# A tile's first weights copied by VectorE instead of loaded by DMA, and two indirect DMAs under way instead of three

## The chip, the cores and the metric

The kernel runs on one core of a Trainium2 chip. The metric is the device time of one execution in microseconds (us); lower is better. TensorE is PE in the rows, VectorE is DVE, ScalarE is ACT, GpSimd is POOL and SyncE is SP; a small q behind a name is that engine's sequencer or queue.

## What is computed

The input is 32 sequences of 256 tokens, 8192 tokens of 128 channels. The block is x + 0.5 FFN(LN(x)), then x + attention(LN(x)), then again x + 0.5 FFN(LN(x)), all in fp32. The FFN is a mixture of 8 experts with one expert per token (the largest logit):

```
logits = xf @ gate_w.T + gate_b
top1 = argmax(logits)
for e in range(8):
    h = relu(xf @ w1[e].T + b1[e])     # 128 -> 512
    y = h @ w2[e].T + b2[e]            # 512 -> 128
    out = out + where(top1 == e, y, 0)
```

The attention works on every fourth token of a segment of 256, shifted by the head number modulo 4: 16 heads of 8 channels, 64 queries and 64 keys each.

## The kernel before

The program has three stages, one behind the other: the first FFN (ffn0, to about 241 us of the span), the attention (to about 380 us) and the second FFN (ffn1).

**An FFN.** Tokens are first sorted by expert. VectorE works out a row number for each token (`pick`, `place_rows`; L700 writes the numbers), in four groups of chunks of 512 tokens. GpSimd then scatters 128 tokens at a time to their rows of `sorted_rows` in DRAM by an indirect DMA (L448, 64 of them for each FFN). `list_tiles` makes a table of 71 tiles (WORK = 64 + 7) of 128 rows with the same expert, in three spans; L758 says that a span's table is there. SyncE loads a tile's rows into a ring of 40 slots (`load_rows`, L366), four tiles to a table load, and, in the kernel before, also the tile's first weights (`stage_weights`, L380). Rows that pad an expert's last tile are written by `store_pads` (L389); the last span is loaded after these.

**A tile.** In `experts` VectorE normalises the rows (L772 `x_stage`), TensorE transposes them (L1030), VectorE copies the result from PSUM (L779 `xT`), TensorE multiplies by the first weights (L1040, four products of 128x128), ScalarE applies bias and relu (L485), TensorE multiplies by the second weights (L1051, four products, `w2_sb` addressed by a register with the expert's number), VectorE adds the residual and the second bias (L787, L795) and in ffn0 takes the moments (L803). GpSimd scatters the tile's result back to token order by an indirect DMA (L456, 71 for each FFN). The transposes run two tiles ahead (AHEAD), the normalisations four (DEEP).

**The first weights.** `w_pack` holds for each of 8 experts the first weights, the first bias and the second bias: 644 fp32 values in each partition, loaded once. For each tile one expert's part is copied into one of six slots of `stage_w`, since TensorE and ScalarE read it at a fixed place.

**GpSimd's queue.** `pool_order` is a fixed list of 270 indirect DMAs: for each FFN the rows of the first three groups, in ffn1 then 14 results, the rows of the last group, and the other results. Ahead of each DMA stands a memset of 256 columns (L441, `pause`), and a DMA is issued only when the one UNDER_WAY places before it has landed. Where ffn0's last result has landed, SyncE loads the tokens again for the attention (L412).

Of the kernel before, what the change touches and what calls it, by code (L numbers as in the profile page):

```python
# [16 lines left out]
P = 128  # L17
# [35 lines left out]
def macaron_kernel(nc, x, w_qkv, b_qkv, gate_w, gate_b, w1, b1, w2, b2, consts, out):  # L53
# [40 lines left out]
    PACK = HID + HC + D  # L94
    WEIGHT_SLOTS = 6

    AHEAD = 2
    DEEP = 4
# [32 lines left out]
    UNDER_WAY = 3  # L131
# [17 lines left out]
    def number(f, i):  # L149
        return f * WORK + i  # L150
# [19 lines left out]
    with ExitStack() as ctx:  # L170
# [91 lines left out]
        stage_w = sb("stage_w", [P, WEIGHT_SLOTS, PACK])  # L262
# [35 lines left out]
        landed = [sem(f"landed{s}") for s in range(UNDER_WAY)]  # L298
# [4 lines left out]
        w_staged = [sem(f"w_staged{w}") for w in range(WEIGHT_SLOTS)]  # L303
# [24 lines left out]
        def wait_landed(eng, q):  # L328

            for m in range(max(q - UNDER_WAY + 1, 0), q + 1):  # L330
                eng.wait_ge(landed[m % UNDER_WAY], 16 * (m // UNDER_WAY + 1))

# [8 lines left out]
        def _(sp):  # L341
# [14 lines left out]
            sp.wait_ge(pack_loaded, 48)  # L356
# [12 lines left out]

            def stage_weights(f, i, n):  # L370
                expert = load4(sp, ENGINE.SP, expert_of[f], i, E - 1)
                for j in range(n):
                    m = number(f, i + j)
                    if m >= WEIGHT_SLOTS:
                        freed = m - WEIGHT_SLOTS + 1
                        sp.wait_ge(h_done, freed)
                        sp.wait_ge(relu_done, freed)
                        sp.wait_ge(residual_ready, freed)
                    w = m % WEIGHT_SLOTS
                    sp.dma_start(stage_w[:, w:w + 1, :],  # L380
                                 w_pack[:, bass.ds(expert[j], 1), :]).then_inc(w_staged[w], 16)
# [9 lines left out]
            for f in range(2):  # L391
                for g in range(1, LAST + 1):
# [3 lines left out]
                    if g == 1:  # L396
                        stage_weights(f, *quads[0])
# [3 lines left out]
                    load_rows(f, *quads[0])  # L401
                    for q in range(1, len(quads) + 1):
                        if q < len(quads):
                            load_rows(f, *quads[q])
                        if q >= 2 or g > 1:
                            stage_weights(f, *quads[q - 1])
                        if g == LAST - 1 and q == len(quads):
                            store_pads(f)
# [7 lines left out]
        def _(pool):  # L416
# [20 lines left out]
            for q, item in enumerate(pool_order):  # L437
# [4 lines left out]
                if item[0] == "rows":  # L442
# [3 lines left out]
                    if q >= UNDER_WAY:  # L446
                        pool.wait_ge(landed[q % UNDER_WAY], 16 * (q // UNDER_WAY))
# [776 lines left out]
```

## Time and profile before

| what | value |
|---|---|
| median of 3 runs | 540.75 us (540.58 to 543.07) |
| the profiled execution, its own time | 543.11 us |
| its span | 541.3 us |
| TensorE busy | 436.2 us, 81% of the span |
| VectorE busy | 321.9 us, 59% |
| GpSimd busy | 356.0 us, 66% |
| DMA bytes moved | 90.23 MB |

The times of an engine's operations come from the one profiled execution; its own time lies 1.8 us over its span and 2.4 us over the median of the runs. An engine that is busy longest need not set the end: the chain of work says which wait ended last at each point.

### The profile page before, as it was taken

To read this page: it belongs to the slowest core of one execution; us is meant where nothing else is said; L and a number is where in the kernel's file an instruction comes from. 1 tells how busy PE (TensorE), PEld (TensorE's weight loads), DVE (VectorE), ACT (ScalarE), POOL (GpSimd) and SP (SyncE) were. 2 spreads that over 40 slices of the span, in tenths; PEclk is the share of its full clock that TensorE was granted. 3 is DMA by queue.
4 is the path that set the end of the run, shared out by engine and by line. 5 is a ranking of instruction groups with operands and counts; after the bars stand their busy time and mean duration, and the time that the engine had idled before them with its cause. 6 is when DMAs were issued, how large, how long until landed. Compare 5 with 4: busy or idle time off the path is not lost.

```text
span 541.3 us, 13538 instructions
## 1 busy us (share of the span) xinstructions
PE 436.2 (81%) x3914; PEld 412.1 (76%) x3914; DVE 321.9 (59%) x1229; ACT 274.3 (51%) x862; POOL 356.0 (66%) x557
## 2 busy tenths in 40 slices
PE   2999149799969999606688888688899996999980
PEld 1999149799959999604577667567899996999980
DVE  1548766366635666302688989887676752555530
ACT  0322016455635666303879888574555555455640
POOL 1068888887787887860000048585887878788886
PEclk9999999999989999955879797855799999899995
DMA  8953157488748775119000001132576785777610
GB/s 240 335 168 136 56 165 261 134 285 272 251 141 283 260 266 210 41 33 306 11 0 3 1 22 51 34 141 74 197 269 225 231 298 159 272 272 258 221 63 21
DMA packets 73191, 90.23 MB, mean 167 GB/s; under 512 B 11517, under 2 KB 49666, under 8 KB 72992
## 3 DMA queue, kind: packets, MB, share of 16 engines
q1 hardware_dynamic: 63760, 71.24, 40.2%
q0 software_dynamic: 8640, 17.52, 10.0%
q8 instruction: 35, 0.57, 0.4%
q10 hardware_dynamic: 720, 0.60, 0.4%
q14 instruction: 36, 0.29, 0.2%
HBM read 23.82 MB, written 19.62 MB: 80 GB/s over the span
## 4 chain that ended last, share of the span: by engine, by line
PE 55%; POOL 15%; DVE 11%; DMA 8%; issue 5%; ACT 4%; SPq 2%; ACTq 0%; POOLq 0%; DVEq 0%
PE classes L1051 19%; PE bank L1040 13%; POOL sorted_rows L448 7%; PE classes L1040 6%; POOL pause L441 4%; PE bank L1089 3%; PE bank L1030 3%; DMA sorted_rows<-x_sb,rows 2%; POOL x L456 2%; DVE row_max L865 2%; POOL out_x L456 2%; DMA x<-y_rows,tile_rows 2%; DVE probs L867 2%; PE bank L986 2%; PE bank L1124 2%
## 5 line engine op out<-in xcount | busy, mean ns | idle before, releaser
L448 POOL DMA_INDIRECT sorted_rows<-x_sb,rows x128 | 124.8, 975 | 138.7 <-DVE rows L700 111.9
L485 ACT ACTIVATE hT<-bank,stage_w 128x128 f32<-128x128 f32 x380 | 108.6, 369 | 101.2 <-PE bank L1040 96.7
L1051 PE MATMUL classes<-w_sb,hT 128*128 x1136 | 153.3, 280 | 0.0
L1051 PEld LDWEIGHTS classes<-w_sb,hT 128*128 128x128 f32 x1136 | 141.2, 196 | 0.8 <-issue 0.8
L1040 PE MATMUL bank<-xT,stage_w 128*128 128x128 f32 x760 | 104.6, 283 | 0.3 <-DVE xT L779 0.3
L1040 PEld LDWEIGHTS bank<-xT,stage_w 128*128 128x128 f32 x760 | 96.8, 200 | 0.6 <-issue 0.6
L441 POOL MEMSET pause<- 128x256 f32 x269 | 91.3, 339 | 0.1
L779 DVE COPY xT<-bank 128x128 f32<-128x128 f32 x142 | 41.1, 291 | 77.5 <-PE bank L1030 74.3
L456 POOL DMA_INDIRECT x<-y_rows,tile_rows x71 | 70.2, 989 | 21.5 <-issue 9.2
L456 POOL DMA_INDIRECT out_x<-y_rows,tile_rows x71 | 70.6, 994 | 20.1 <-issue 11.4
L485 ACT ACTIVATE hT<-classes,stage_w 128x128 f32<-128x128 f32 x188 | 53.8, 369 | 45.5 <-PE classes L1040 44.0
L772 DVE TENSOR_SCALAR x_stage<-tile_rows 128x128 f32<-128x128 f32 x142 | 56.3, 402 | 23.4 <-DMA tile_rows<-sorted_rows 22.5
L1030 PE MATMUL bank<-cst,x_stage 128*128 128x128 f32 x142 | 40.3, 287 | 20.9 <-DVE x_stage L772 20.9
L795 DVE SCALAR_TENSOR_TENSOR y_rows<-classes,residual 128x128 f32<-128x128 f32 x142 | 41.4, 291 | 25.5 <-PE classes L1051 11.0
L1040 PE MATMUL classes<-xT,stage_w 128*128 128x128 f32 x376 | 51.5, 282 | 0.2 <-issue 0.2
L1040 PEld LDWEIGHTS classes<-xT,stage_w 128*128 128x128 f32 x376 | 47.4, 198 | 0.5 <-issue 0.5
L477 ACT ACTIVATE xc_T<-bank 128x512 f32<-128x512 f32 x32 | 19.1, 600 | 54.1 <-PE bank L986 53.9
L986 PE MATMUL bank<-cst,x_sb 128*128 128x128 f32 x128 | 30.9, 389 | 19.2 <-DMA x_sb<-x 19.2
L986 PEld LDWEIGHTS bank<-cst,x_sb 128*128 128x128 f32 x128 | 22.9, 214 | 27.3 <-issue 27.3
L787 DVE SCALAR_TENSOR_TENSOR residual<-stage_w,tile_rows 128x128 f32<-128x128 f32 x142 | 41.2, 290 | 0.2
L1030 PEld LDWEIGHTS bank<-cst,x_stage 128*128 128x128 f32 x142 | 21.0, 148 | 21.7 <-DVE x_stage L772 13.2
L1089 PE MATMUL bank<-wqkv_c,xc_T 128*128 128x104 f32 x128 | 23.4, 340 | 8.7 <-ACT k_by_head L522 8.0
(115 smaller groups left out, 536.9 us busy)
## 6 DMA issues: line engine op xcount, KB each, us to landing
stage_w<-w_pack SPq DMA_DIRECT2D x142, 322.0 KB
tile_rows<-sorted_rows SPq DMA_DIRECT2D x142, 68.0 KB
x_sb<-x SPq DMA_DIRECT2D x16, 268.0 KB, 5.3
x_sb<-in_x SPq DMA_DIRECT2D x16, 256.0 KB, 5.3
w_pack<-in_w SPq DMA_DIRECT2D x1, 2048.0 KB, 9.7
w_sb<-in_w SPq DMA_DIRECT2D x1, 2048.0 KB, 12.0
sorted_rows<-x_sb,rows POOLq DMA_INDIRECT x128
sorted_rows<-filler SPq DMA_DIRECT2D x17, 68.0 KB, 5.6
```

What stands on the lines that cost most here:

```text
L441: nc.gpsimd.memset(pause[:], 0.0).then_inc(paused, 1)
L448: pool.indirect_dma_start(out=sorted_rows, out_offset=bass.IndirectOffsetOnAxis(ap=rows[k][:, t:t + 1], axis=0), in_=x_sb[:, groups[k][0] ...
L456: pool.indirect_dma_start(out=(x1, out)[f], out_offset=bass.IndirectOffsetOnAxis(ap=tile_no[:, s, :], axis=0), in_=y_rows[:, s, 0:(OUT_W, ...
L485: last = nc.scalar.activation(hT[:, n % HIDDEN, c, :], bank[n % HIDDEN][:, c * P:(c + 1) * P], ACT.Relu, bias=stage_w[:, n % WEIGHT_SLOTS, ...
L772: nc.vector.tensor_scalar(x_stage[:, n % DEEP, :], tile_rows[:, s, 0:D], tile_rows[:, s, C_MEAN:C_MEAN + 1], tile_rows[:, s, C_RSTD:C_RSTD ...
L779: nc.vector.tensor_copy(xT[:, n % DEEP, :], bank[6 + n % 2][:, 0:P]).then_inc(xT_copied, 1)
L787: nc.vector.scalar_tensor_tensor(out=residual[:, n % 3, :], in0=stage_w[:, w, HID + HC:PACK], scalar=0.5, in1=tile_rows[:, s, 0:D], op0=AL ...
L795: nc.vector.scalar_tensor_tensor(out=y_rows[:, s, 0:D], in0=bank[4 + n % 2][:, 0:D], scalar=0.5, in1=residual[:, n % 3, :], op0=ALU.mult, ...
L986: last = nc.tensor.transpose(bank[stream_bank(n)][:, r * P:(r + 1) * P], x_sb[:, c * R + r, 0:D], ident)
L1030: nc.tensor.transpose(bank[6 + n % 2][:, 0:P], x_stage[:, n % DEEP, :], ident).then_inc(xT_done, 1)
L1040: last = nc.tensor.matmul(bank[n % HIDDEN][:, c * P:(c + 1) * P], stage_w[:, w, c * P:(c + 1) * P], xT[:, n % DEEP, :], start=True, stop=True)
L1051: last = nc.tensor.matmul(bank[4 + n % 2][:, 0:D], hT[:, n % HIDDEN, c, :], w2_sb[:, bass.ds(expert[i], 1), c, :], start=(c == 0), stop=(c ...
```

## The change

SyncE's DMA of a tile's first weights is gone. VectorE copies them instead, from `w_pack` at the place that a register with the expert's number names, four tiles ahead (STAGES); only weights and first bias are copied (STAGED, 516 values in place of 644), and the second bias is read from `w_pack` by the same register where the residual is made. `pack_loaded` is now waited for by VectorE in place of SyncE. GpSimd waits for the DMA two places back in place of three. The core of the diff:

```diff
     PACK = HID + HC + D
+    STAGED = HID + HC
     WEIGHT_SLOTS = 6
     AHEAD = 2
+    STAGES = 4
...
-    UNDER_WAY = 3
...
-        stage_w = sb("stage_w", [P, WEIGHT_SLOTS, PACK])
+        stage_w = sb("stage_w", [P, WEIGHT_SLOTS, STAGED])
...
-            for m in range(max(q - UNDER_WAY + 1, 0), q + 1):
-                eng.wait_ge(landed[m % UNDER_WAY], 16 * (m // UNDER_WAY + 1))
+            for m in (q - 1, q):
+                if m >= 0:
+                    eng.wait_ge(landed[m % 2], 16 * (m // 2 + 1))
...
-            sp.wait_ge(pack_loaded, 48)
...
-            def stage_weights(f, i, n):
-                expert = load4(sp, ENGINE.SP, expert_of[f], i, E - 1)
-                for j in range(n):
-                    m = number(f, i + j)
-                    if m >= WEIGHT_SLOTS:
-                        freed = m - WEIGHT_SLOTS + 1
-                        sp.wait_ge(h_done, freed)
-                        sp.wait_ge(relu_done, freed)
-                        sp.wait_ge(residual_ready, freed)
-                    w = m % WEIGHT_SLOTS
-                    sp.dma_start(stage_w[:, w:w + 1, :],
-                                 w_pack[:, bass.ds(expert[j], 1), :]).then_inc(w_staged[w], 16)
...
-                    load_rows(f, *quads[0])
-                    for q in range(1, len(quads) + 1):
-                        if q < len(quads):
-                            load_rows(f, *quads[q])
-                        if q >= 2 or g > 1:
-                            stage_weights(f, *quads[q - 1])
-                        if g == LAST - 1 and q == len(quads):
-                            store_pads(f)
+                    for quad in quads:
+                        load_rows(f, *quad)
+                    if g == LAST - 1:
+                        store_pads(f)
...
-                    if q >= UNDER_WAY:
-                        pool.wait_ge(landed[q % UNDER_WAY], 16 * (q // UNDER_WAY))
+                    if q >= 2:
+                        pool.wait_ge(landed[q % 2], 16 * (q // 2))
...
+                def stage_weights(i):
+
+                    if i % QUAD == 0:
+                        if i in listed:
+                            dve.wait_ge(tabled, listed[i] + 1)
+                        for j, value in enumerate(load4(dve, ENGINE.DVE, expert_of[f], i, E - 1)):
+                            expert[i + j] = value
+                    n = number(f, i)
+                    if n >= WEIGHT_SLOTS:
+                        dve.wait_ge(relu_done, n + 1 - WEIGHT_SLOTS)
+                    nc.vector.tensor_copy(stage_w[:, n % WEIGHT_SLOTS, :],
+                                          w_pack[:, bass.ds(expert[i], 1), 0:STAGED]).then_inc(w_staged, 1)
...
-                        out=residual[:, n % 3, :], in0=stage_w[:, w, HID + HC:PACK], scalar=0.5,
+                        out=residual[:, n % 3, :], in0=w_pack[:, bass.ds(expert[i], 1), STAGED:PACK], scalar=0.5,
...
+                for i in range(STAGES):
+                    stage_weights(i)
                 for i in range(DEEP):
                     stage(i)
...
+                    if i + STAGES < WORK:
+                        stage_weights(i + STAGES)
...
+            dve.wait_ge(pack_loaded, 48)
             experts(0, {})
...
-                    pe.wait_ge(w_staged[w], 16 * (n // WEIGHT_SLOTS + 1))
+                    pe.wait_ge(w_staged, n + 1)
```

On VectorE, in the middle of ffn0, one tile's instructions before are these (an ISA row is a register operation):

```order
L779 COPY xT<-bank 128x128 [waits xT_done]
L772 TENSOR_SCALAR x_stage<-tile_rows 128x128 [waits xT_done,rows_loaded8]
L787 SCALAR_TENSOR_TENSOR residual<-stage_w,tile_rows 128x128 [waits y_summed,w_staged5]
L795 SCALAR_TENSOR_TENSOR y_rows<-classes,residual 128x128 [waits residual_ready,y_done]
L803 BN_STATS y_rows<-y_rows 128x6 [waits y_summed]
```

and now, in the same part of ffn0:

```order
L778 COPY xT<-bank 128x128 [waits xT_done]
L755 TENSOR_SCALAR x_stage<-tile_rows 128x128 [waits xT_done,rows_loaded3]
L772 ISA [waits relu_done]
L772 COPY stage_w<-w_pack 128x516
L784 ISA [waits y_summed]
L784 SCALAR_TENSOR_TENSOR residual<-w_pack,tile_rows 128x128
L792 SCALAR_TENSOR_TENSOR y_rows<-classes,residual 128x128 [waits residual_ready,y_done]
L800 BN_STATS y_rows<-y_rows 128x6 [waits y_summed]
```

The copy and two register operations have come in between the normalisation and the residual; every fourth tile a table load (L338) comes ahead of them.

On SyncE, at the end of the second span of an FFN, the last weights of the span stood ahead of the pads before:

```order
L380 ISA [waits residual_ready,relu_done,h_done]
L380 DMA stage_w<-w_pack 128x644
L335 TENSOR_LOAD pad_row [waits tabled]
L389 ISA
L389 DMA sorted_rows<-filler 128x136
```

Now the span's last rows stand there, and nothing that waits for the tiles' work:

```order
L368 ISA
L368 DMA tile_rows<-sorted_rows 128x136
L338 TENSOR_LOAD pad_row [waits tabled]
L378 ISA
L378 DMA sorted_rows<-filler 128x136
```

On GpSimd, the second to the fourth scatter of the program waited like this before:

```order
L448 DMA sorted_rows<-x_sb,rows 66688x136
L441 MEMSET pause 128x256 [waits paused]
L448 DMA sorted_rows<-x_sb,rows 66688x136
L441 MEMSET pause 128x256 [waits paused]
L448 DMA sorted_rows<-x_sb,rows 66688x136 [waits landed0]
```

and now the third already waits for the first to land:

```order
L431 DMA sorted_rows<-x_sb,rows 66688x136
L424 MEMSET pause 128x256 [waits paused]
L431 DMA sorted_rows<-x_sb,rows 66688x136 [waits landed0]
L424 MEMSET pause 128x256 [waits paused]
L431 DMA sorted_rows<-x_sb,rows 66688x136 [waits landed1]
```

The list of the 270 DMAs itself is the same.

## Rows read from the trace of the kernel before

**Rows 1.** The page, part 1: busy time, share of the span, instructions of GpSimd.

```profile
PE 436.2 (81%) x3914; PEld 412.1 (76%) x3914; DVE 321.9 (59%) x1229; ACT 274.3 (51%) x862; POOL 356.0 (66%) x557
```

**Rows 2.** The chain of work in order of time: start us, us, what.

```profile
51.64 4.21 DMA sorted_rows<-x_sb,rows
...
100.25 2.28 DMA sorted_rows<-x_sb,rows
...
239.19 2.12 DMA x<-y_rows,tile_rows
241.38 3.14 DMA x_sb<-x
```

**Rows 3.** Timeline of GpSimd, ffn0: start us, us, line, operation, [idle before].

```profile
35.58 0.96 POOL L448 DMA_INDIRECT sorted_rows<-x_sb,rows  x1 [2.77 <-DMA sorted_rows<-x_sb,rows]
...
37.03 0.96 POOL L448 DMA_INDIRECT sorted_rows<-x_sb,rows  x1 [0.16 <-issue]
...
125.85 1.00 POOL L456 DMA_INDIRECT x<-y_rows,tile_rows  x1 [0.17 <-issue]
...
224.46 0.98 POOL L456 DMA_INDIRECT x<-y_rows,tile_rows  x1 [0.17 <-DVE y_rows L803]
...
239.19 0.98 POOL L456 DMA_INDIRECT x<-y_rows,tile_rows  x1 [0.17 <-issue]
```

**Rows 4.** Timeline of GpSimd, ffn1.

```profile
374.73 0.96 POOL L448 DMA_INDIRECT sorted_rows<-x_sb,rows  x1 [4.83 <-DVE rows L700]
...
422.15 1.06 POOL L448 DMA_INDIRECT sorted_rows<-x_sb,rows  x1 [0.17 <-issue]
...
536.11 0.98 POOL L456 DMA_INDIRECT out_x<-y_rows,tile_rows  x1 [0.17 <-issue]
```

**Rows 5.** Busy time of the engines by stretch, ffn1.

```profile
445.00:460.60 15.60, 11.45 (x100) 10.97 (x99) 5.17 (x21) 7.60 (x27) 13.03 (x21) 0.93 0.53 171
460.60:520.80 60.20, 60.20 (x520) 60.20 (x521) 32.27 (x126) 34.20 (x120) 49.27 (x76) 0.96 0.69 237
```

**Rows 6.** What SyncE's queue waited for: us in total, times, longest.

```profile
SPq L378 <- ACT hT L485: 56.0, 53, 2.7
```

**Rows 7.** Groups by line: count | busy us, mean ns | idle before.

```profile
L772 DVE TENSOR_SCALAR x_stage<-tile_rows 128x128 f32<-128x128 f32 x142 | 56.3, 402 | 23.4 <-DMA tile_rows<-sorted_rows 22.5 <-DVE raw L640 0.2 <-issue 0.2
...
L740 DVE TENSOR_TENSOR expert_m<-chosen,cst 128x256 f32<-128x256 f32 x2 | 0.8, 420 | 0.0
...
L448 POOL DMA_INDIRECT sorted_rows<-x_sb,rows x128 | 124.8, 975 | 138.7 <-DVE rows L700 111.9 <-issue 19.1 <-DMA sorted_rows<-x_sb,rows 7.6
...
L456 POOL DMA_INDIRECT x<-y_rows,tile_rows x71 | 70.2, 989 | 21.5 <-issue 9.2 <-DMA x<-y_rows,tile_rows 6.8 <-DVE y_rows L803 5.4
```

**Rows 8.** Timeline of VectorE, ffn0, a stretch without waits.

```profile
107.48 0.27 DVE L779 COPY xT<-bank 128x128 f32<-128x128 f32 x1
...
108.53 0.27 DVE L779 COPY xT<-bank 128x128 f32<-128x128 f32 x1
```

**Rows 9.** Timeline of both engines, where a normalisation precedes GpSimd's own work.

```profile
96.49 0.34 DVE L772 TENSOR_SCALAR x_stage<-tile_rows 128x128 f32<-128x128 f32 x1
96.68 0.39 POOL L441 MEMSET pause<- 128x256 f32 x1
...
516.31 0.34 DVE L772 TENSOR_SCALAR x_stage<-tile_rows 128x128 f32<-128x128 f32 x1
...
516.58 1.12 POOL L456 DMA_INDIRECT out_x<-y_rows,tile_rows  x1 [0.17 <-issue]
```

**Rows 10.** Register operations: duration ns min/median/max.

```profile
L1051 PEldq FUSED_REGOPS  x568: 46/46/46, 79.7 to 525.1; - x190
...
L335 PEldq TENSOR_LOAD <-expert_of x36: 327/334/1053, 76.6 to 518.6; - x36
```

**Rows 11.** The page, part 6: DMA issues of a tile's weights.

```profile
stage_w<-w_pack SPq DMA_DIRECT2D x142, 322.0 KB
```

**Rows 12.** Timeline of VectorE: the row numbers of ffn1's last group are ready.

```profile
413.88 0.28 DVE L700 CAST rows<-rows_f 128x16 uint32<-128x16 f32 x1
```

More of the change, by code:

```diff
@@ L297, in macaron_kernel @@
         routed, tabled = sem("routed"), sem("tabled")
-        landed = [sem(f"landed{s}") for s in range(UNDER_WAY)]
+        landed = [sem(f"landed{s}") for s in range(2)]
         pads_stored = sem("pads_stored")
@@ L302, in macaron_kernel @@
         rows_loaded = [sem(f"rows_loaded{q}") for q in range(QUADS)]
-        w_staged = [sem(f"w_staged{w}") for w in range(WEIGHT_SLOTS)]
+        w_staged = sem("w_staged")
         x_staged, xT_done, xT_copied = sem("x_staged"), sem("xT_done"), sem("xT_copied")
@@ L395, in _ @@
                     sp.wait_ge(tabled, list_no[f, g] + 1)
-                    if g == 1:
-                        stage_weights(f, *quads[0])
                     wait_landed(sp, pool_no["rows", (f, g), groups[f, g][1] * R - 1])
@@ L445, in _ @@
                         pool.wait_ge(routed, phase_no[k] + 1)
-                    if q >= UNDER_WAY:
-                        pool.wait_ge(landed[q % UNDER_WAY], 16 * (q // UNDER_WAY))
+                    if q >= 2:
+                        pool.wait_ge(landed[q % 2], 16 * (q // 2))
                     pool.indirect_dma_start(
                         out=sorted_rows, out_offset=bass.IndirectOffsetOnAxis(ap=rows[k][:, t:t + 1], axis=0),
-                        in_=x_sb[:, groups[k][0] * R + t, :], in_offset=None).then_inc(landed[q % UNDER_WAY], 16)
+                        in_=x_sb[:, groups[k][0] * R + t, :], in_offset=None).then_inc(landed[q % 2], 16)
                 else:
@@ L454, in _ @@
                     pool.wait_ge(y_ready if f == 0 else y_summed, number(f, i) + 1)
-                    pool.wait_ge(landed[q % UNDER_WAY], 16 * (q // UNDER_WAY))
+                    pool.wait_ge(landed[q % 2], 16 * (q // 2))
                     pool.indirect_dma_start(
@@ L458, in _ @@
                         in_=y_rows[:, s, 0:(OUT_W, D)[f]], in_offset=None, bounds_check=TOKENS - 1,
-                        oob_is_err=False).then_inc(landed[q % UNDER_WAY], 16)
+                        oob_is_err=False).then_inc(landed[q % 2], 16)
         @block.scalar
@@ L774, in stage @@
                                             ALU.subtract, ALU.mult).then_inc(x_staged, 1)
+                listed = {spans[k][0]: list_no[k] for k in spans if k[0] == f}
+                expert = {}
+                def stage_weights(i):
[9 more added lines that the diff above has]
+                                          w_pack[:, bass.ds(expert[i], 1), 0:STAGED]).then_inc(w_staged, 1)
                 def copy_xT(i):
@@ L782, in add_residual @@
                     n, s = number(f, i), ring(f, i)
-                    w = n % WEIGHT_SLOTS
-                    dve.wait_ge(w_staged[w], 16 * (n // WEIGHT_SLOTS + 1))
                     if n >= 3:
```

## The prediction, made before the changed kernel ran

> **What bounds the kernel now.** TensorE is the busiest engine, 81% of the span against GpSimd's 66% [rows 1], so the page alone would point at it. I read the chain of work next. It follows GpSimd's queue at three places: the scatters of ffn0 up to the last row of the third group, issued at 100.25; ffn0's last result, issued at 239.19, landed 2.12 us later and followed at once by the attention's loads [rows 2]; and the last result of ffn1, issued at 536.11 of 541.3 [rows 4]. In both FFNs it is GpSimd's 135 indirect DMAs that end last. TensorE's 71 tiles are done some 15 us before (520.80, the end of its last full stretch [rows 5]).
>
> The timeline of GpSimd gives the queue's pace. A scatter follows the one before in 37.03 - 35.58 = 1.45 us [rows 3] when nothing is waited for; ten results take 239.19 - 224.46 = 14.73, so 1.473 each [rows 3]. Against this I hold the stretches in which it should run without a break:
> - ffn0, 61 issues from 35.58 to the first result at 125.85 [rows 3]: 90.3, of which 61 x 1.45 = 88.5 are work, 1.8 waits;
> - ffn0, the 70 steps from there to 239.19 [rows 3]: 113.3, of which 70 x 1.473 = 103.1 are work, 10.2 waits;
> - ffn1, the 102 steps from 374.73 to 536.11 [rows 4]: 161.4, of which 32 x 1.45 + 70 x 1.473 = 149.5 are work, 11.9 waits.
>
> So 23.9 us are waits of a saturated queue, and they are waits for landing: a scatter beside the weights' transfers took 4.21 us, one beside little took 2.28, a result in the quiet end 2.12 [rows 2]. Three places of 1.45 to 1.47 us cover 2.3 us well and 4.2 just not.
>
> **The change, part by part.**
>
> *The DMA of the weights goes.* 142 transfers of 322 KB [rows 11] are 45.7 of the page's 90.23 MB, and they leave the very stretches in which GpSimd waits. I take the 23.9 us of waits as gone: -23.9. SyncE also stops waiting for the tiles' work, 56.0 us in 53 waits [rows 6]. The pads and the last span's rows stood behind these, and TensorE had only 11.45 of 15.60 us to do around 450 [rows 5]. That gap closes, but TensorE is not what ends last, so it is worth nothing by itself; its cover is GpSimd's queue, and without that it would be worth the 4.2 us.
>
> *Two under way in place of three.* The third scatter of the program now waits for the first, as the fourth did before it (2.77 us idle, 35.58 [rows 3]): one place more is behind this wait, +1.45. After it, an issue waits if the one two places back, issued 2.90 to 2.95 us before, has not landed. At 2.28 it has: nothing. With the tiles' rows still being loaded, and instructions being fetched, some will land later than that. The ends: 0 for each of the 62 + 70 + 102 = 234 issues, or what results wait now with three under way beside the weights, 10.2 / 70 = 0.15, times 234 = 35. I take 0.04, near the quiet end, because the transfers left over are a fifth of the weights' size: 234 x 0.04 = +9.4.
>
> *VectorE's copy.* A VectorE operation on 256 columns records 0.42 us [rows 7]; the normalisation, on 128 columns, 0.34 at its shortest [rows 9]. If the copy passes one column a cycle, at the slope that such operations show (0.42 for 256, 0.27 for a copy of 128 [rows 8], so 1.1 to 1.2 ns a column), it records about 0.71; if two, 0.34 + 194 x 1.1 ns = 0.55. Without waits a tile's five operations take 108.53 - 107.48 = 1.05 [rows 8], each about 0.2 to 0.25 although it records 0.28. The copy adds 0.45 to 0.6, the two register operations 0.046 each on TensorE's queue, the table load 0.33 for four tiles [rows 10]: 0.1 + 0.08. A tile of ffn0 then takes VectorE 1.7 to 1.85, and TensorE 60.20 / 31 tiles = 1.94 [rows 5]. So VectorE hides it under TensorE, barely. In ffn1 the moments are gone (0.2 less), but some 34 steps of routing and listing of about 0.3 come in. I let this, and the four copies ahead of ffn1's first normalisation (2 us), delay tiles by up to 7 us, hidden by the 15 us between TensorE's end and GpSimd's. The row numbers of ffn1's last group were ready at 413.88 and used at 422.15 [rows 12, 4]: 8 us of cover there.
>
> *What the copy does to GpSimd.* This decides. The normalisation averages 402 ns [rows 7] against 0.34 undisturbed: it waits for GpSimd. The reverse is seen as well: a pause of 0.39 in place of 0.33 that starts 0.19 behind a normalisation, a result's issue of 1.12 in place of 0.98 that starts 0.27 behind one [rows 9]. Whatever the two share, the normalisation holds it briefly and seldom at a bad moment: GpSimd's DMAs average 975 and 989 ns [rows 7] against 0.96 and 0.98 in the rows of its timeline [rows 3], 0.01 for each. The copy is of the same kind, one fp32 source in SBUF to SBUF, with four times the columns. If only the length of a hit grows it costs 0.04 a tile; if the number of hits grows as well, 0.16. I take 0.12, nearer the second, since a longer hold both reaches more starts and lasts longer: 142 x 0.12 = +17.0. The ends are 0 and 0.16 x 142 = 23.
>
> The Trainium skill, page SBUF — State Buffer, section Who interferes with whom, speaks against the change: a VectorE operation that uses both of its ports and a GpSimd one exclude each other for their whole length, and descriptors that GpSimd writes wait for VectorE. The page VectorE: DVE Perf Modes, section What auto-detection actually checks, puts an fp32 copy within SBUF in that class if its columns are even. The rows above agree as far as they go. By the page's full length each copy would cost its 0.55 us, and the term would be 78 in place of 17.
>
> Sum: -23.9 + 1.45 + 9.4 + 17.0 = +4.0. The profiled execution would have a span of 545.3; the median of the runs, 540.75, becomes **544.8**.
>
> **The rivals.**
> - **A, the forecast** (0.44): the landings speed up, and the held port and the shorter queue take it back. 538 to 552.
> - **B, faster** (0.26): the copy costs GpSimd nothing, because it runs on one port or GpSimd's writes are buffered. For it: most normalisations left no mark. Then -23.9 + 1.45 + 9.4 = -13.0; the row numbers of ffn1's last group, with VectorE slower, are no longer in time, +1.6. 529.4. It decides below 0.06 a tile: there the sum is -4.
> - **C, landings stay late** (0.13): without the weights two under way is still too few, because rows are now loaded in bursts of 16 to 24 tiles. At 0.1 an issue instead of 0.04 the sum is 14 higher, 559; at 0.15 it is 571. Against it: SyncE needs about 0.5 us for each of these 68 KB.
> - **D, VectorE becomes the bound** (0.12): the register operations don't overlap with the work ahead of them. In ffn0 the 55 tiles from the second span on must fit between about 112 and 243, 2.4 us each. At 2.6 ffn0 ends 12 later, and ffn1, 71 x 2.4 + 10 from 382 on, at 562 in place of 540: together 579. Against it: 1.7 to 1.85 by the rows.
> - **E, the full lock** (0.05): each copy stops GpSimd for all of its 0.55, as that section of the skill has it. -23.9 + 1.45 + 9.4 + 78 = +65, 606. Against it: a normalisation of 0.34 never cost GpSimd more than 0.14 in the rows shown.
>
> **How the numbers follow.** The time is A's. About 0.5%, 2.7 us, is what a measurement of this kernel can tell. A lies over +0.5% with 0.30 of its 0.44, within with 0.11, under with 0.03; B is faster with 0.24 and same with 0.02; C is slower with 0.11, same 0.02; D slower 0.11, same 0.01; E slower. Faster 0.27, same 0.16, slower 0.57. The range of 8 in 10 runs from 528, just under B, to 560, C at its milder price; left out are B's lower part and the upper parts of C, D and E. A's own range is 538 to 552.
>
> **What would show it.** In the new profile GpSimd's scatter in quiet should still be 0.96, but the mean of the indirect DMAs and pauses together should rise by about 0.1 a tile, with long ones behind copies (A); unchanged means are B. The waits of GpSimd for landings should shrink to under 10 us; more is C. VectorE should still idle before the xT copy, waiting for the transpose; if TensorE waits for xT or for the staged weights, it is D. The copy should record 0.55 (0.71: one port, B more likely). SyncE's wait for ScalarE must be gone, and TensorE's gaps near 155 and 450 closed. The prediction is wrong if the copy leaves GpSimd alone, or if landings are not what GpSimd's 23.9 us were.

## The result, and the profile after

The changed kernel takes 579.3 us, median of 10 runs (575.95 to 584.88), against 542.8 us of the kernel before in the same job (540.58 to 544.01): ratio 1.069, 95% interval 1.0649 to 1.0731. It is slower by 36.5 us; 4.0 were predicted, with a range up to 560. The direction was right, the size was not. The profiled execution has a span of 575.6 us.

The page, part 1: TensorE and GpSimd do what they did in [rows 1], within 12 us, in a span that is 34 us longer. So most of the added time is idle time: GpSimd's busy time grew by 11.3 us, to 367.3. The copies show as 50 us more of VectorE.

```profile
PE 431.4 (75%) x3914; PEld 407.4 (71%) x3914; DVE 371.5 (65%) x1371; ACT 273.1 (47%) x862; POOL 367.3 (64%) x557
```

The timeline of GpSimd answers [rows 3, 4]: start us, us, line, operation, [idle before]. (L431 and L439 are the scatter and the result DMA, L448 and L456 before; L424 is the pause. In some of the kernels below these are one line less.)

```profile
29.55 1.13 POOL L431 DMA_INDIRECT sorted_rows<-x_sb,rows  x1 [26.27 <-DVE rows L683]
...
36.61 0.97 POOL L431 DMA_INDIRECT sorted_rows<-x_sb,rows  x1 [4.13 <-DMA sorted_rows<-x_sb,rows]
...
133.00 1.11 POOL L439 DMA_INDIRECT x<-y_rows,tile_rows  x1 [0.39 <-issue]
...
238.11 0.98 POOL L439 DMA_INDIRECT x<-y_rows,tile_rows  x1 [0.17 <-issue]
...
239.78 0.98 POOL L439 DMA_INDIRECT x<-y_rows,tile_rows  x1 [0.36 <-issue]
...
241.25 0.98 POOL L439 DMA_INDIRECT x<-y_rows,tile_rows  x1 [0.17 <-issue]
...
242.93 0.98 POOL L439 DMA_INDIRECT x<-y_rows,tile_rows  x1 [0.37 <-issue]
...
257.08 0.98 POOL L439 DMA_INDIRECT x<-y_rows,tile_rows  x1 [0.17 <-issue]
...
394.87 0.96 POOL L431 DMA_INDIRECT sorted_rows<-x_sb,rows  x1 [5.76 <-DVE rows L683]
...
570.60 0.98 POOL L439 DMA_INDIRECT out_x<-y_rows,tile_rows  x1 [0.24 <-issue]
```

Set against the paces of the prediction, the time over them has not gone but doubled:
- third scatter to first result, 62 steps: 96.4 us, 6.5 over the clean pace (was 1.8 in 61 steps);
- the 70 steps of results to 257.08: 124.1, so 1.773 each; 21.0 over (was 10.2);
- ffn1, the 102 steps from 394.87 to 570.60: 175.7, 26.2 over (was 11.9).

That is 53.7 us in place of 23.9. Of the 29.8 added, some 11 are GpSimd's own operations, which have become longer (its busy time); the rest are waits. The remaining difference to before is 2.5 us ahead of the fourth scatter (1.1 of them before the first scatter, at 29.55 here and 28.41 before) and some 2 us in the attention part.

The rows at 239.78 and 242.93 are the telling ones. Nothing but GpSimd computes there, as the row below shows, and still every other result waits 0.2 us more than the 0.17 it always takes. The view puts that down to "issue". (Columns: stretch, length, busy time and count of PE, PEld, VectorE, ScalarE, GpSimd, clock, DMA share, GB/s.)

```profile
230.00:257.00 27.00, 0.00 (x0) 0.00 (x0) 0.00 (x0) 0.00 (x0) 22.27 (x35) 0.50 0.11 34
```

The chain of work shows why. In order of time: start us, us, what. First a scatter that waits for a scatter, then a result that waits for a result.

```profile
98.94 3.87 DMA sorted_rows<-x_sb,rows
102.81 0.27 issue
103.08 0.96 POOL sorted_rows L431
...
440.37 3.60 DMA out_x<-y_rows,tile_rows
...
444.00 0.02 POOLq L438
...
444.06 0.03 POOLq L439
444.09 0.55 issue
444.64 0.02 POOLq L430
444.66 0.16 issue
444.82 1.11 POOL out_x L439
```

The scatter starts 0.27 us after the landing. The result starts 444.82 - 443.98 = 0.84 after, where 443.98 is the landing's end: in between, GpSimd's queue passes the landing's wait as an instruction of its own (L438) and a register move (L439, for the bounds check), and then 0.7 us go by. The row L430 in it is already the wait of the next DMA in the list, a scatter: the queue runs ahead of the operations. I call the gap from landing to start the notice; it is 0.83 in ffn0 and 0.84 to 0.85 in ffn1.

With two under way, a result finds its predecessor's predecessor issued 2.95 us ago; it starts on time only if that landed within 2.95 - 0.83 = 2.1 us. The quiet landing of [rows 2] is 2.12 to 2.28, and the median of all landings in this trace is 2.32. In the quiet rows above, two results take 241.25 - 238.11 = 3.14 us, which is a quiet landing of 2.31 and 0.83. With three under way the same sum is 4.42 - 0.83 = 3.6, and most landings make it.

Of the other things that the prediction named, the groups by line (count | busy us, mean ns | idle before) show these. The pause averaged 339 ns in the kernel before, the DMAs 975 and 989 [rows 7].

```profile
L772 DVE COPY stage_w<-w_pack 128x516 f32 x142 | 69.7, 494 | 2.7 <-DVEq L741 1.0 <-DVE raw L623 0.7
...
L778 DVE COPY xT<-bank 128x128 f32<-128x128 f32 x142 | 41.1, 290 | 48.9 <-PE bank L1032 47.4 <-issue 0.8
...
L431 POOL DMA_INDIRECT sorted_rows<-x_sb,rows x128 | 127.0, 992 | 145.7 <-DVE rows L683 115.7 <-issue 19.8 <-DMA sorted_rows<-x_sb,rows 10.2
L424 POOL MEMSET pause<- 128x256 f32 x269 | 95.8, 356 | 0.1
L439 POOL DMA_INDIRECT out_x<-y_rows,tile_rows x71 | 72.3, 1018 | 29.2 <-issue 15.9 <-DVE y_rows L792 8.0 <-DMA out_x<-y_rows,tile_rows 4.3
```

VectorE still idles 47.4 us before the transposes' copy, so it is not the bound. GpSimd's three operations are longer by 17, 17 and 24 to 29 ns in the mean, about 10 us in all. One case that looks like it in the timeline, VectorE's copy first, GpSimd's pause (0.33 undisturbed) behind it:

```profile
87.41 0.42 DVE L772 COPY stage_w<-w_pack 128x516 f32 x1
...
87.53 0.55 POOL L424 MEMSET pause<- 128x256 f32 x1
```

And TensorE is fed. In ffn0 it is busy for the whole of this stretch (85.91 us of it before), at 62 GB/s of traffic in place of 219. The gap of [rows 5], 4.15 us, is one of 1.5 us now, some 20 us later as all of ffn1 is. It brings nothing, since GpSimd ends both parts:

```profile
133.00:224.00 91.00, 91.00 (x818) 91.00 (x818) 73.63 (x280) 54.56 (x192) 68.39 (x98) 1.00 0.23 62
460.60:485.00 24.40, 22.91 (x204) 22.53 (x203) 15.96 (x61) 13.68 (x48) 18.09 (x27) 1.00 0.28 77
```

### The profile page after: what moved, and what is told of

The parts are those of the page before. It is cut to its first block, busy times and chain, and to the rows that moved or that the text cites. A ratio compares the mean times of both kernels' runs of the same rounds, so it can differ in the third digit from the quotient of the medians.

```text
span 575.6 us, 13401 instructions
## 1 busy us (share of the span) xinstructions
PE 431.4 (75%) x3914; PEld 407.4 (71%) x3914; DVE 371.5 (65%) x1371; ACT 273.1 (47%) x862; POOL 367.3 (64%) x557
## 3 DMA queue, kind: packets, MB, share of 16 engines
q1 hardware_dynamic: 43312, 24.41, 16.3%
## 4 chain that ended last, share of the span: by engine, by line
PE 46%; POOL 20%; DVE 12%; DMA 8%; issue 8%; ACT 3%; SPq 1%; POOLq 0%; ACTq 0%; DVEq 0%
PE classes L1053 16%; PE bank L1042 11%; POOL sorted_rows L431 9%; POOL pause L424 6%; PE classes L1042 5%; DMA sorted_rows<-x_sb,rows 5%; POOL out_x L439 3%; PE bank L1091 3%; POOL x L439 3%; DVE row_max L866 2%; PE bank L1032 2%; DVE probs L868 2%; PE bank L1154 2%; PE bank L988 2%; PE classes L1112 1%
## 5 line engine op out<-in xcount | busy, mean ns | idle before, releaser
L431 POOL DMA_INDIRECT sorted_rows<-x_sb,rows x128 | 127.0, 992 | 145.7 <-DVE rows L683 115.7
L1053 PE MATMUL classes<-w_sb,hT 128*128 x1136 | 150.7, 277 | 1.1 <-DVE y_rows L792 1.1
L1053 PEld LDWEIGHTS classes<-w_sb,hT 128*128 128x128 f32 x1136 | 138.7, 193 | 1.6 <-issue 1.6
L424 POOL MEMSET pause<- 128x256 f32 x269 | 95.8, 356 | 0.1
L439 POOL DMA_INDIRECT out_x<-y_rows,tile_rows x71 | 72.3, 1018 | 29.2 <-issue 15.9
L439 POOL DMA_INDIRECT x<-y_rows,tile_rows x71 | 72.3, 1018 | 28.6 <-issue 15.2
L778 DVE COPY xT<-bank 128x128 f32<-128x128 f32 x142 | 41.1, 290 | 48.9 <-PE bank L1032 47.4
L772 DVE COPY stage_w<-w_pack 128x516 f32 x142 | 69.7, 494 | 2.7 <-DVEq L741 1.0
L755 DVE TENSOR_SCALAR x_stage<-tile_rows 128x128 f32<-128x128 f32 x142 | 55.2, 394 | 11.7 <-DMA tile_rows<-sorted_rows 11.6
L792 DVE SCALAR_TENSOR_TENSOR y_rows<-classes,residual 128x128 f32<-128x128 f32 x142 | 39.9, 281 | 7.9 <-PE classes L1053 7.9
L784 DVE SCALAR_TENSOR_TENSOR residual<-w_pack,tile_rows 128x128 f32<-128x128 f32 x142 | 39.7, 279 | 0.3
```

The lines of the kernel that those rows point to most:

```text
L424: nc.gpsimd.memset(pause[:], 0.0).then_inc(paused, 1)
L431: pool.indirect_dma_start(out=sorted_rows, out_offset=bass.IndirectOffsetOnAxis(ap=rows[k][:, t:t + 1], axis=0), in_=x_sb[:, groups[k][0] ...
L439: pool.indirect_dma_start(out=(x1, out)[f], out_offset=bass.IndirectOffsetOnAxis(ap=tile_no[:, s, :], axis=0), in_=y_rows[:, s, 0:(OUT_W, ...
L755: nc.vector.tensor_scalar(x_stage[:, n % DEEP, :], tile_rows[:, s, 0:D], tile_rows[:, s, C_MEAN:C_MEAN + 1], tile_rows[:, s, C_RSTD:C_RSTD ...
L772: nc.vector.tensor_copy(stage_w[:, n % WEIGHT_SLOTS, :], w_pack[:, bass.ds(expert[i], 1), 0:STAGED]).then_inc(w_staged, 1)
L778: nc.vector.tensor_copy(xT[:, n % DEEP, :], bank[6 + n % 2][:, 0:P]).then_inc(xT_copied, 1)
```

## Experiments

Two theories. **The notice**: two under way is too few because a result needs 0.83 us more than its landing, and that is nearly all of the loss. **The port**: the copies hold GpSimd, and that is most of it.

**How many under way, with and without the copies.** Four kernels. In the kernel before, one number:

```
-    UNDER_WAY = 3
+    UNDER_WAY = 2        (in another kernel 4)
```

In the changed kernel, three, and four, in place of two:

```
-        landed = [sem(f"landed{s}") for s in range(2)]
+        landed = [sem(f"landed{s}") for s in range(3)]
...
-                    pool.wait_ge(landed[q % 2], 16 * (q // 2))
+                    pool.wait_ge(landed[q % 3], 16 * (q // 3))
```

Expected, before with two: 

> The kernel before with one edit: at most two indirect DMAs under way instead of three; SP still stages the weights by DMA. Theory 1 (notice time): a result's indirect DMA starts about 0.83 us after the landing that it waits for, in both traces, so with two under way it waits whenever a landing comes later than about 2.1 us after its issue; the landings of the kernel before (median 2.6 to 3.2 us) are all later than that. Replaying its recorded landings with two under way adds about 38 us in each expert part: 610 to 620 us, or down to about 595 if fewer DMAs under way land sooner. Rival (the port): two under way alone is worth what the prediction gave it, 0.04 us an issue and 9.4 us in all, and the slowdown of the change came mainly from the copies: 548 to 555 us.

Expected, changed with three: 

> The changed kernel with one edit: at most three indirect DMAs under way again; VectorE still copies the weights. Theory 1 (notice time): its recorded landings with three under way leave about 20 us less in each expert part: 535 to 540 us, a little faster than the kernel before or even with it. Rival (the port): the copies cost GpSimd some 30 us or more whatever is under way, and giving back the third saves only the 9.4 us: about 570 us.

Expected, before with four: 

> The kernel before with four under way instead of three. Theory 1: its GpSimd queue still waits for late landings with three (23.9 us in all by the rows of before); the replay of its recorded landings with four saves 8 to 13 us in the first expert part and 7.5 to 11 in the second: 520 to 525 us. Rival: a fourth DMA under way only makes each land later, since the transfers are what is slow: 538 to 542 us, no change.

Expected, changed with four: 

> The changed kernel with four under way instead of two. Theory 1: once landings are not waited for, only the port's toll is left (about 10 us by the longer entries of its trace), and three is already enough for most: 530 to 538 us, within 3 us of the same kernel with three under way. Rival (the port): about 570 us as with three.

**The copies made short.** The same kernel with the copy cut from its 516 columns to 4, at four, three and two under way. It measures the removal of SyncE's weight DMAs without the copies' toll. The first six tiles keep the full copy; the tiles after them compute with the weights of these, so only the time is read.

```
+                    wide = STAGED if n < WEIGHT_SLOTS else 4
-                    nc.vector.tensor_copy(stage_w[:, n % WEIGHT_SLOTS, :],
-                                          w_pack[:, bass.ds(expert[i], 1), 0:STAGED]).then_inc(w_staged, 1)
+                    nc.vector.tensor_copy(stage_w[:, n % WEIGHT_SLOTS, 0:wide],
+                                          w_pack[:, bass.ds(expert[i], 1), 0:wide]).then_inc(w_staged, 1)
```

Expected, four: 

> The changed kernel with four under way, and the copy of VectorE cut from all its columns to 4 from the seventh tile on (the experts then compute with the weights of the first six tiles; only the time is read). Four under way gave 538.1 us with full copies and 525.8 us with SP's DMAs, so the copies cost 12.4 us there. Theory 2 (the port): that is GpSimd held while a copy runs; its pause memset (356 ns against 339) and its indirect DMAs (999 and 1017 ns against 975 and 989) go back to the lower values, and the time to 525 to 529 us. Rival (not the copies' length: the register loads, or VectorE's place in the chain): 536 to 540 us.

Expected, two: 

> The changed kernel as it is, two under way, with VectorE's copy cut to 4 columns from the seventh tile on (the experts then compute with the weights of the first six tiles; only the time is read). With four under way that cut was worth 13 us. Theory 2: what the copies take from GpSimd lies partly beneath its waits for landings here: a replay with undisturbed entries gives 566 to 571 us. Rival: with a wait at nearly every entry the toll is hidden altogether, 576 to 580 us; or it adds in full, 565 us or less.

Expected, three: 

> The changed kernel with three under way and VectorE's copy cut to 4 columns from the seventh tile on (the experts then compute with the weights of the first six tiles; only the time is read). It measures alone what the prediction gave 23.9 us for: SP's weight DMAs gone, and the landings sooner, without the copies' toll and without the third's loss. Theory: the gain is only what the kernel before still waited for with three under way; with four it was nothing (525.0 against 525.8 us), with two 34 us (570.9 against 605.0). With three some 8 to 12 us: 529 to 533 us. Rival (the prediction's own term): 517 us, which the kernels with four already speak against.

Measured, medians in us, with the ratio to the kernel before and its 95% interval:

| under way | weights by SyncE's DMA | copies cut to 4 columns | full copies |
|---|---|---|---|
| 2 | 605.0, 1.1166 (1.1115 to 1.1216) | 570.9, 1.055 (1.0501 to 1.0599) | 579.3, 1.069 (1.0649 to 1.0731) |
| 3 | 540.9, the kernel before | 531.2, 0.9816 (0.9783 to 0.9848) | 542.9, 1.0025 (0.9995 to 1.0055) |
| 4 | 525.8, 0.9713 (0.9674 to 0.9752) | 525.0, 0.971 (0.9658 to 0.9762) | 538.1, 0.9955 (0.9924 to 0.9985) |

Read down a column for what the DMAs under way are worth: from three to two costs 64, 40 and 36 us. Read along a row for the copies: with three under way -9.7 for the DMAs gone, +11.7 for the copies; with four -0.8 and +13.1. The rows mix runs of several jobs, in which the kernel before took 540.5 to 542.8, so a difference is good to some 2 us. The changed kernel with its third given back is the kernel before again, within its interval. The notice theory gave 595 to 620, 535 to 540, 520 to 525 and 530 to 538 for the first four and was right or within 3 us, except that three and four were to be within 3 us of one another and are 4.8 apart. The rivals gave 548 to 555, 570, 538 to 542 and 570, and were near none.

Two of the waits of GpSimd (us in total, times, longest) in the kernel before with two under way, then the same with four:

```profile
POOL sorted_rows L448 <- DMA sorted_rows<-x_sb,rows: 30.3, 35, 4.5
POOL x L456 <- DMA x<-y_rows,tile_rows: 20.5, 13, 3.0
```

```profile
POOL sorted_rows L448 <- DMA sorted_rows<-x_sb,rows: 1.9, 2, 1.5
...
POOL x L456 <- DMA x<-y_rows,tile_rows: 0.3, 2, 0.2
```

What the copies do is seen without waits at four under way. GpSimd's operations with SyncE's DMAs, with the copies, and with the short ones (duration in ns: min/median/max):

```profile
L441 POOL MEMSET pause<- x269: 311/342/390, 28.5 to 519.7; 128x256 f32 x135
L448 POOL DMA_INDIRECT sorted_rows<-x_sb,rows x128: 963/964/1207, 27.3 to 433.9; - x128
```

```profile
L423 POOL MEMSET pause<- x269: 311/341/598, 29.6 to 530.5; 128x256 f32 x135
L430 POOL DMA_INDIRECT sorted_rows<-x_sb,rows x128: 964/966/1426, 28.4 to 441.3; - x128
L771 DVE COPY stage_w<-w_pack x142: 414/436/900, 76.0 to 507.6; 128x516 f32 x142
```

```profile
L423 POOL MEMSET pause<- x269: 312/343/469, 29.6 to 518.4; 128x256 f32 x135
L430 POOL DMA_INDIRECT sorted_rows<-x_sb,rows x128: 967/967/1135, 28.4 to 432.4; - x128
```

The medians are the same in all three; only the long ones come and go. Between the last two kernels the busy time of the pauses differs by 4.0 us, that of the scatters by 2.5 and that of the results by 3.5: 10.0 of the 13.1 us are GpSimd's own operations. So the toll is not VectorE's fuller queue, in the main. A copy costs 13.1 / 142 = 0.092 us, not its length of 0.44. Some copies are themselves the one that waits (up to 0.90); which share of them meets GpSimd at a bad moment was not counted. (With short copies the experts' results differ, and so may the second routing; the count of tiles is fixed.)

**Another form of the copy**, at four under way.

```
-                    nc.vector.tensor_copy(stage_w[:, n % WEIGHT_SLOTS, :], w_pack[...])
+                    nc.vector.tensor_tensor(stage_w[...], w_pack[...], zeros[...], ALU.add)
```

Expected: 

> The changed kernel with four under way, the copy done as an addition of a tile of zeros (tensor_tensor, two fp32 operands read). Theory 2a (only the fast forms of VectorE, as the plain copy is, hold GpSimd): the addition takes longer (0.55 to 0.65 us against 0.49) but GpSimd's pause and DMAs fall back to 339, 975 and 989 ns: 526 to 531 us. Rival 2b (any long VectorE access that takes both operands' paths holds GpSimd): the toll grows with the longer operation, 540 to 545 us.

Measured: 541.3 us, ratio 1.0008 (0.9976 to 1.0039), inside the band of rival 2b. The rows:

```profile
L424 POOL MEMSET pause<- x269: 311/342/417, 28.2 to 533.2; 128x256 f32 x135
L431 POOL DMA_INDIRECT sorted_rows<-x_sb,rows x128: 963/965/1473, 27.0 to 444.7; - x128
L773 DVE TENSOR_TENSOR stage_w<-w_pack,zeros x142: 681/689/745, 74.5 to 512.3; 128x516 f32<-128x516 f32 x142
```

The addition never waits (745 at most) and leaves the memset alone (417 at most, against 598), but holds the indirect DMAs as long as the copy did or longer: their busy time is 13.1 us over that with short copies. So of the two theories neither is whole, since one of GpSimd's operations is freed and the other is not. Behind these rows stands the Trainium skill, page SBUF — State Buffer, section Who interferes with whom: an instruction with two SBUF inputs contends with a GpSimd one that reads SBUF, not with one that only writes. The memset agrees. The page also infers that such an addition leaves descriptor generation alone; here it does not. The indirect DMA of this kernel takes its list of rows from SBUF, which would make it a reader in the page's sense; no run here tests that.

**Where the notice comes from.** First, no bounds check on the first 60 results, so no register move (`x1` has 128 rows more here, into which padding rows go that the check dropped):

```
-                        in_=y_rows[:, s, 0:(OUT_W, D)[f]], in_offset=None, bounds_check=TOKENS - 1,
-                        oob_is_err=False).then_inc(landed[q % 2], 16)
+                        in_=y_rows[:, s, 0:(OUT_W, D)[f]], in_offset=None, 
+                        **({} if f == 0 and i < 60 else dict(bounds_check=TOKENS - 1, oob_is_err=False))).then_inc(landed[q % 2], 16)
```

Expected: 

> The changed kernel with two under way, and one edit: the first 60 of the 71 result DMAs of the first expert part have no bounds check (x1 gets 128 rows more, into which the filler rows go). It tests whether the 0.83 us between a landing and the start of the result that waits for it is the price of the bound's register move behind the wait: a scatter, which has no bounds check, starts 0.27 us after its landing. Theory 1 (the bounds check sets the notice time): these 60 start 0.27 us after their landings; replaying the changed kernel's own landings with that gives 9 to 10 us less in the first expert part: about 570 us. Rival (notice time belongs to a result's other waits or to the DMA itself): 0.83 us stays, 577 to 581 us.

Measured: 576.5 us, 1.0666 (1.0619 to 1.0713): the rival, and within the noise of the changed kernel's 1.069. My theory that the move is the price was wrong. Then the order of the two waits, alone and with the former:

```
-                    pool.wait_ge(y_ready if f == 0 else y_summed, number(f, i) + 1)
                     pool.wait_ge(landed[q % 2], 16 * (q // 2))
+                    pool.wait_ge(y_ready if f == 0 else y_summed, number(f, i) + 1)
```

Expected, waits swapped: 

> The changed kernel with the two waits ahead of each result DMA written in the other order: the landing's first, the row sum's second. In a listing of the instructions the first wait written is carried by the DMA and the second becomes an instruction of its own ahead of it. The run without the bounds check still started its results 0.84 us after the landing; so theory 1b: the notice of 0.83 us comes from the landing's wait being an instruction of its own, after which the DMA still needs its lead, while a scatter carries the landing's wait itself and starts 0.27 us after. Swapped, a result starts about 0.3 us after its landing wherever that is the later of the two: by the replay of the changed kernel's landings 10 us less in the first expert part and 9 in the second, about 560 us. With the bounds check a register move stands in between as well; if that carries the wait, the gap stays 0.8 us and the time 577 to 581 us. Rival (a result DMA needs 0.83 us by its nature): 577 to 581 us too.

Expected, both: 

> Both edits: the waits swapped, and no bounds check on the first 60 result DMAs of the first expert part (so no register move there). It tells the rivals of the swap alone apart. Theory 1b: those 60 results start about 0.3 us after their landings whatever the register move does to the others: about 560 us if the swap alone already gives that, about 568 us if it does not. Rival (by a result's nature): 574 to 578 us, as without the bounds check alone.

Measured: swapped 574.5 us, 1.0618 (1.0573 to 1.0662), a little below the band for "the move carries the wait"; both, 567.8 us, 1.0471 (1.0418 to 1.0524), as theory 1b has it when the swap alone is not enough. From the trace's semaphore records I worked out the gap from landing to start for those of the first 60 results of ffn0 that found their landing late (a count moves by one or two with where late begins). It is one number for each kernel: 0.829 or 0.830 us in the changed kernel (30 of 34), and in the kernel before too (7 of 9); 0.750 without the move (27 of 28); 0.767 or 0.768 swapped (27 of 31); 0.266 or 0.267 with both (7 of 8, the others being on time now). In ffn1 the changed kernel's is 0.845 and the swapped one's 0.783. The chain of the swapped kernel shows the move alone between landing and start (L430 is again the next DMA's wait), and the gap of 0.78:

```profile
436.64 3.91 DMA out_x<-y_rows,tile_rows
...
440.58 0.03 POOLq L439
440.61 0.55 issue
441.16 0.02 POOLq L430
441.18 0.16 issue
441.34 0.98 POOL out_x L439
```

So whatever GpSimd's queue still has to pass after the landing, a wait or a move, costs about 0.5 us beyond its own 0.03; both together hardly more than one. Only where the DMA itself carries the landing's wait is the gap 0.27. In both chains the added time lies in one place: 0.55 us from the move to the queue's next record, with the DMA's own turn in the queue in between.

The timeline of the kernel with both edits has the two kinds side by side, around the last of the 60 results:

```profile
214.12 0.97 POOL L439 DMA_INDIRECT x<-y_rows,tile_rows  x1 [1.90 <-issue]
...
227.25 0.97 POOL L439 DMA_INDIRECT x<-y_rows,tile_rows  x1 [0.16 <-issue]
228.70 0.97 POOL L439 DMA_INDIRECT x<-y_rows,tile_rows  x1 [0.16 <-issue]
230.31 1.00 POOL L439 DMA_INDIRECT x<-y_rows,tile_rows  x1 [0.31 <-issue]
```

From 214.12 to 228.70 ten results follow at 1.46 us each with two under way, none waiting; then the idle 0.31 comes back.

This prices the notice. Over the first 60 results of ffn0 the changed kernel needs 106.8 us and the one with both edits 96.8: 0.17 us less for each. For all 142 results that would be 24 us, an estimate from these two traces, of the 36 that the third one under way is worth; no run shortened the notice of all of them. The rest then is landings too late for two under way with any notice.

**A shorter pause.** `PAUSE = 64` in place of 256, and 16.

Expected, before with four: 

> The kernel before with four under way and the pause memset of GpSimd 64 columns wide instead of 256. Each entry of GpSimd's queue then takes about 1.28 us instead of 1.47. Theory 1: landings of 2.6 to 3.2 us plus the notice of 0.83 stay below four entries (5.1 us), so no wait comes back and GpSimd's queue gets shorter until TensorE bounds the expert parts: 500 to 515 us. Rival: the DMA instruction takes the more the sooner it follows the last one, or landings get later, and the time stays at 523 to 527 us.

Expected, changed with four: 

> The changed kernel with four under way and the pause memset at 64 columns. With the same pause the kernel before with four took 522.2 us and GpSimd waited some 30 us for VectorE's results. Theory: GpSimd is then no longer what everything waits for, so the copies' toll on it is hidden: 520 to 527 us, 11 us or more under the 538.1 us with the wide pause. Rival: the toll, or VectorE's own busier queue (373 against 323 us), still sets the time: 532 to 538 us.

Expected, changed with two: 

> The changed kernel, two under way, with the pause memset at 64 columns: each entry of GpSimd is shorter by 0.15 to 0.19 us, which with four under way saved 30 us. Theory 1: with two, a result's pace is set by its landing and notice (2.3 + 0.83 us over two entries, 1.57 us each) and the shorter pause is mostly waited away; a replay gives 10 to 13 us less, 564 to 570 us. Rival (GpSimd's own work sets the pace with two as well): 548 to 553 us.

Expected, changed with five and 16 columns: 

> The changed kernel with five under way and the pause memset at 16 columns, as a version that may beat both kernels. With four and 64 columns it took 508.4 us, TensorE was 70% of the chain that ended last and GpSimd 2%. Theory: GpSimd no longer bounds it, 504 to 509 us. Rival: DMAs issued still closer slow one another or GpSimd, 512 us or more.

Measured, in this order: 522.2 us, 0.9651 (0.9598 to 0.9705), nearer the rival's time than mine (GpSimd now waits 31.7 us for VectorE's results, 2.7 with the long pause, so the bound had left it after some 4 us); 508.4 us, 0.9405 (0.936 to 0.945), 12 us under the range I had given, which went by the kernel with SyncE's DMAs; 561.4 us, 1.0322 (1.0249 to 1.0395), between the two expectations though nearer the notice's; 510.4 us, 0.9435 (0.9398 to 0.9473), between the theory's 509 and the rival's 512. With two under way, the results of ffn0 run from

```profile
124.36 1.00 POOL L439 DMA_INDIRECT x<-y_rows,tile_rows  x1 [1.17 <-DVE y_rows L800]
...
245.03 0.98 POOL L439 DMA_INDIRECT x<-y_rows,tile_rows  x1 [0.16 <-issue]
```

so 120.7 us for 70 steps, 3.4 fewer than with the long pause, although each pause is 0.15 shorter, 10.6 in all: most of it is waited away. The scatters ahead of them, with their short notice, keep more: 90.7 us for the 62 steps in place of 96.4, of 9.4 saved in pauses. ffn1's 102 steps give 2.9 back. With four under way and 64 columns the changed kernel beats both kernels. There it is faster than the kernel with SyncE's DMAs by 14 us, where with the long pause it was slower by 12: the chain that ended last is mostly TensorE's now (shares of the span, GpSimd's 2%, down from 13% with the long pause), and the copies' toll on GpSimd is covered. Five and 16 columns bring no more.

```profile
PE 70%; DVE 16%; issue 4%; ACT 4%; DMA 2%; POOL 2%; ACTq 0%; DVEq 0%; POOLq 0%; SPq 0%
```

A pointer to those 14 us, with the pause at 64 columns: the normalisation's idle time, first with SyncE's weight DMAs, then with the copies. With the DMAs it waits 15.9 us for a tile's rows, which stand in the same queue as the weights.

```profile
L772 DVE TENSOR_SCALAR x_stage<-tile_rows 128x128 f32<-128x128 f32 x142 | 52.5, 374 | 16.9 <-DMA tile_rows<-sorted_rows 15.9 <-DVE raw L640 0.2 <-issue 0.2
```

```profile
L754 DVE TENSOR_SCALAR x_stage<-tile_rows 128x128 f32<-128x128 f32 x142 | 51.1, 363 | 0.1
```

## Why the prediction was wrong

- **What bounds the kernel**: right. GpSimd's queue ends both expert parts, before and after. Giving it room moved the time until, with four under way and the short pause, the bound left it.
- **Two under way in place of three, 1.45 + 9.4**: the failed step. It cost 36.4 us (542.9 to 579.3). The one place at the start came as said: from the first scatter to the fourth it is 36.61 + 1.45 - 29.55 = 8.5 us in place of 7.2. But "At 2.28 it has: nothing" compared the landing with the 2.95 us between issues and left out the 0.83 of notice: 2.28 + 0.83 is 3.11. So the price was no tail of late landings at 0.04 an issue but a wait at every other result even in quiet, and more from each late landing: (36.4 - 1.45) / 234 = 0.15 an issue. That is the upper end of the range I had written down for this term, taken from waits whose cause I had not looked at. The notice was the same in the kernel before. A row already held a short one: "cover ... 4.2 just not" is not true of the landing alone, since 3 x 1.45 = 4.35 is more than 4.21; that scatter was late only with its 0.27 added.
- **The DMA of the weights goes, -23.9**: landings did get sooner, the size was wrong. With three under way it was -9.7 (540.9 to 531.2). First, not all of the 23.9 were waits for landing: the kernel before with four under way, which hardly waits for one, gained 15.1 us (540.9 to 525.8), and 9.0 are still over the clean paces in it. Second, the median landing fell from 2.70 to 2.32 us, and those of over 3 us from 88 to 22 of 268, so some late ones remain, and with the notice they are waited for. It is what is left to wait for that sizes this term: 34 us with two under way, none with four.
- **What the copy does to GpSimd, +17.0**: right in kind. It was 11.7 with three under way, 13.1 with four, 8.4 with two, where part of it lies beneath waits: 0.06 to 0.09 a copy in place of 0.12. The copy records 0.49 in the mean, 0.42 at its shortest, in place of 0.55.
- The sum of the measured terms, -9.7 + 11.7 + 36.4 = 38.4, leads from 540.9 to 579.3. That it does is no test, since each is the difference of two kernels in a row, and the terms depend on their order: two under way costs 64 us if it is taken first. Against the kernel before in its own job the change is 36.5.
- **Rivals**: B (the copy costs nothing) is out, and so is E (0.55 each): 0.09. (B's sum at its limit of 0.06 is -4.5 and not -4.) D is out: VectorE idles, TensorE is busy for 91.00 of 91.00 us. C, "two under way is still too few", is what came, and at its price of 0.15 (571) it was the nearest; its reason, rows loaded in bursts, was not the main one, since results wait where no rows are loaded (230 to 257). I had given it 0.13. The range failed because it took C at its milder price.
- **SyncE and the gaps**: its wait for ScalarE is gone and TensorE's gaps are closed but for 1.5 us, as said, at no gain, as said.

What stays open is why an indirect DMA needs some 0.5 us more when GpSimd's queue has an instruction to pass after the landing. The runs show the price, where in the chain it lies and that it is paid once, not the cause. The 14 us between the two kernels with the pause at 64 columns were not tested further: the tiles' rows behind the weights in SyncE's queue are argued from the rows, not shown.

## What to carry to other kernels

- The number of DMAs under way must cover the landing and the time from landing to the next start, and the second is to be read in the chain for each kind of waiting instruction, not assumed from the quickest. Where that sum is just over the spacing, one DMA fewer puts a wait at every turn.
- Waits that a queue has now are not a sum to be credited: what removing traffic brings depends on how many are under way, 34, 10 and 0 us here.
- Put the wait that comes last on the DMA itself, and the earlier ones ahead of it. Look in the chain where it went: here the order of the waits alone gave 4 to 5 us, since the register move took the wait, and both edits 11.5.

## What was not expected of the hardware

- A GpSimd indirect DMA starts 0.267 us after the landing whose wait it carries itself, and 0.75 to 0.85 us after it where a wait or a register move of the queue stands between.
- A copy of 516 fp32 columns on VectorE records 0.414 us at its shortest, an addition of the same size 0.681. The copy lengthens GpSimd's memset (up to 0.60 from 0.34) and its DMAs, and is itself held (up to 0.90); the addition lengthens only the DMAs (up to 1.47 from 0.96) and is never held.
- Either costs GpSimd about 0.1 us each in the mean (13.1 and, from 525.0 to 541.3, 16.3 us for 142), not its length.
